# Second attention of a two-block gated transformer: where VectorE makes its two versions of the keys, and how the rows are quantised

**Profile.** How to read it: one execution, slowest core, us unless ns; L and a number is a source line. 1 busy time by engine, 2 the same in 40 slices (tenths; PEclk the granted TensorE clock), 3 DMA queues, 4 the chain that set the end, 5 groups by cost and what they waited for, 6 DMA issues and landing times.

```text
span 3233.2 us, 135957 instructions
## 1 busy us (share of the span) xinstructions
PE 3119.3 (96%) x58670; PEld 1889.6 (58%) x58692; DVE 2849.0 (88%) x3130; ACT 2491.6 (77%) x4821; POOL 2617.6 (81%) x1419
## 2 busy tenths in 40 slices
PE   7988999999999999999999999999999999998997
PEld 3334666666666666666666666666666666664554
DVE  6888899999999999989999999999988999955888
ACT  6877987777777777777777777777777777767896
POOL 1228899999899999899999989999989899953677
PEclk9998999999999999999999999999999999999998
DMA  3002444434444344443444444444434443340000
GB/s 99 1 1 74 128 122 126 122 115 126 130 125 128 111 125 125 123 128 118 118 121 129 124 126 120 124 122 127 123 116 120 120 125 115 118 152 1 2 12 18
DMA packets 237001, 336.38 MB, mean 104 GB/s; under 512 B 39926, under 2 KB 161140, under 8 KB 236020
## 3 DMA queue, kind: packets, MB, share of 16 engines
q1 hardware_dynamic: 236404, 327.69, 34.3%
HBM read 124.14 MB, written 102.76 MB: 70 GB/s over the span
## 4 chain that ended last, share of the span: by engine, by line
PE 85%; ACT 6%; issue 4%; DVE 3%; POOL 2%; DMA 0%; SPq 0%; POOLq 0%; ACTq 0%; DVEq 0%
PE psum L853 30%; PE psum L924 11%; PE psum L910 9%; PE psum L883 8%; PE psum L951 8%; PE psum L865 6%; PE psum L962 4%; ACT x_expo L422 2%; PE psum L941 2%; PE psum L933 2%; ACT x_expo L1871 1%; PE psum L1696 1%; PE psum L1706 1%; ACT f_probs L1113 1%; DVE x_negmax L516 1%
## 5 line engine op out<-in xcount | busy, mean ns | idle before, releaser
L1451 POOL TENSOR_TENSOR f_rotated<-f_times_cos,f_times_sin 128x1024 f32<-128x1024 f32 x384 | 909.0, 2367 | 2.9 <-DVE f_times_sin L1275 2.8
L1459 POOL TENSOR_TENSOR f_rotated<-f_rotated,f_rnorm 128x1024 f32<-128x1024 f32 x384 | 725.7, 1907 | 13.2 <-ACT f_rnorm L1093 12.8
L1102 ACT COPY f_qkT<-psum 128x1024 f32<-128x1024 f32 x384 | 369.7, 1015 | 377.4 <-PE psum L865 377.3
L1274 DVE TENSOR_TENSOR f_times_cos<-psum,f_rot 128x1024 f32<-128x1024 f32 x384 | 469.6, 1223 | 156.3 <-ACT f_squares L1079 154.0
L1443 POOL TENSOR_TENSOR f_probs<-f_probs,f_rowsum 128x1024 f32<-128x1024 f32 x192 | 365.4, 1903 | 255.8 <-DVE f_rowsum L1312 254.3
L853 PE MATMUL psum<-w_qkv,f_xs 128*128 128x512 f32 x1152 | 530.8, 605 | 6.6 <-ACT f_qkT L1102 2.7
L1079 ACT ACTIVATE f_squares<-psum 128x1024 f32<-128x1024 f32 x384 | 393.5, 1025 | 174.3 <-PE psum L853 173.1
L853 PE MATMUL psum<-w_next,f_xs 128*128 128x512 f32 x1152 | 522.7, 597 | 2.2 <-issue 2.2
L1275 DVE TENSOR_TENSOR f_times_sin<-psum,f_rot 128x1024 f32<-128x1024 f32 x384 | 466.2, 1214 | 0.0
L1282 DVE TENSOR_REDUCE f_sumsq<-f_squares 128x16 f32<-128x1024 f32 x384 | 454.7, 1185 | 0.5 <-issue 0.5
L853 PEld LDWEIGHTS psum<-w_qkv,f_xs 128*128 128x128 f32 x1152 | 217.1, 193 | 267.0 <-issue 256.2
(11 more groups left out here) (186 smaller groups left out, 5686.7 us busy)
## 6 DMA issues: line engine op xcount, KB each, us to landing
f_v_moved<-f_v SPq DMA_DIRECT2D x768, 128.0 KB
turned_blocks<-w_qkv SPq DMA_DIRECT2D x192, 512.0 KB, 2.6
f_probsT<-turned_blocks SPq DMA_DIRECT2D x768, 128.0 KB
w_qkv<-in_l_wqkv SPq DMA_DIRECT2D x36, 128.0 KB, 3.5
w_next<-in_l_wqkv SPq DMA_DIRECT2D x36, 128.0 KB, 2.5
w_o<-in_l_wo SPq DMA_DIRECT2D x6, 512.0 KB, 4.2
w_qkv<-in_ctxT SPq DMA_DIRECT2D x1, 2048.0 KB, 8.8
w<-in_l_w SPq DMA_DIRECT2D x6, 341.0 KB
```

The lines of the kernel that those rows point to most:

```text
L1102: act.copy(qkT[u % 2][:, part].rearrange("p t (j n) -> p j t n", j=2), pair(("qT", "kT")[part], u).rearrange("p (j t n) -> p j t n", j=2, ...
L1274: dve.tensor_tensor(by_half(times_cos[part][:, :]), halves(taken), table(0), ALU.mult)
L1451: pool.tensor_tensor(rotated[u % 2][:, part].rearrange("p h d -> p (h d)"), times_cos[part][:, :], times_sin[part][:, :], ALU.add).then_in ...
L1459: pool.tensor_tensor(rt, rt, rnorm[u % 2][:, part * H:(part + 1) * H].unsqueeze(2).broadcast_to([P, H, HD]), ALU.mult).then_inc(normalised ...
```

**Starting point.**

- median of 3 runs: 3236.7 us (3235.17 to 3243.94)
- the profiled execution, its own time: 3235.06 us
- its span: 3233.2 us, granted clock 0.989
- busy over the span: PE 96%, DVE 88%, POOL 81%, ACT 77%
- second attention with the quantised layer: from about 2920 us to the end
- VectorE's key versions (L2005): 16 calls, 759 to 811 ns each
- products by the inverse scale (L2072): 32 calls of 128x128, 233 to 1994 ns, median 277 ns
- L2072 of the last chunk, two calls at 3227.18 us: 0.74 us
- L2079 of the last chunk: 0.29 us

**Computes.**

```python
# second attention: 16 heads of 8, queries from layernorm(x), keys and values from ctx_1024
scores = einsum('bhqd,bhkd->bhqk', Qh, Kh) / sqrt(8)
attn = softmax(scores - max(scores));  attn = clip(attn, 1e-12, None);  attn = attn / sum(attn)
x = x + tanh(g_xattn[1]) * ((attn @ Vh) @ Wo.T + bo)
# quantised layer on xn = layernorm(x), by rows of 128
x_scale = maximum(max(abs(xn), axis=-1), 1e-6) / 127
x_q = clip(round(xn / x_scale), -128, 127).astype(int8)
x = x + tanh(g_ffn[1]) * ((x_q @ weight_q.T) * x_scale * weight_scale + bias)
```

**Modification.** VectorE makes both of its key versions ahead of the row maxima of the next step's first half, where the second version came after the maxima and the inversion of the sums. In the quantisation, up to four products of 128x128 by a scale of each partition, each adding the rounding constant, become one product of two tensors of 128x512, the second of them the inverse scales repeated along the row. The rounding constant is added in the second operation and subtracted in the third, both of which were there before.

```diff
@@ quantise
                     size = len(chunk(g))
-                    for n in range(size):
-                        q = dve.tensor_scalar(c[:, n, :], c[:, n, :], inv[g % 2][:, n:n + 1], ROUND, ALU.mult, ALU.add)
-                    q.then_inc(quantised, 1)
+                    dve.tensor_tensor(c[:, 0:size, :], c[:, 0:size, :], inv[g % 2][:, 0:size].unsqueeze(2).broadcast_to([P, size, D]),
+                                      ALU.mult).then_inc(quantised, 1)
                     dve.wait_ge(quantised, 3 * g + SCALED)
-                    dve.tensor_scalar(c[:, 0:size, :], c[:, 0:size, :], ROUND, 127.0, ALU.subtract, ALU.min).then_inc(quantised, 1)
+                    dve.tensor_scalar(c[:, 0:size, :], c[:, 0:size, :], ROUND, ROUND + 127.0, ALU.add, ALU.min).then_inc(quantised, 1)
                     dve.wait_ge(quantised, 3 * g + ROUNDED)
                     if g >= 2:
                         dve.wait_ge(steps_turned, g - 1)
-                    dve.tensor_scalar(steps[g % 2][:, 0:size, :], c[:, 0:size, :], -128.0, None, ALU.max).then_inc(quantised, 1)
+                    dve.tensor_scalar(steps[g % 2][:, 0:size, :], c[:, 0:size, :], ROUND, -128.0, ALU.subtract, ALU.max).then_inc(quantised, 1)
@@ VectorE's order in a step
                     clip_weights(step - 1, 1)
                     bias_k(step + 3, 0)
+                    bias_k(step + 3, 1)
                     row_maxima(step + 1, 0)
                     invert(step, 1)
-                    bias_k(step + 3, 1)
```

**Effect.** New time over old: 0.9954, so close to no change.

The changed kernel took 3220.95 us (median of 6, 3218.54 to 3225.96) beside 3238.34 us (median of 6) for the kernel before: a ratio of 0.9954, 95% interval 0.9943 to 0.9965, which is 14.9 us less (11 to 18). The profiled execution took 3225.96 us, the longest of the six.

What follows compares the result with a forecast made beforehand. The prediction took both edits to act through VectorE's order in the last tenth of the span. From 3236.7 us it subtracted 4.5 for the keys and 1 for the end chunks: 3231.2 us, between 3227.0 and 3236.0.

Steps and rivals of the forecast that it cites:

- ScalarE's wait for VectorE's second version: Keys, second attention: the second version ends over a microsecond earlier, so ScalarE's wait, 6.7 us in 6 groups, goes.
- two thirds of the 6.7 us: Keys: 4.5 us of ScalarE's removed wait is kept, since ScalarE's order and the exponentials stay and other waits grow.
- the maxima, half a microsecond later: Row maxima behind the keys: move back some 0.55 us at no cost, as ScalarE asks over two microseconds on.
- the quantisation within the steps: Five chunks in the steps: no gain, as VectorE's second operation waits for GpSimd instead.
- The sum: Quantisation in the steps: 0.65 + 1.90 + 0.43 ends where 2.53 + 0.04 + 0.43 ended, within 0.1 us.
- the four chunks at the end: Quantisation at the end, where GpSimd is less in the way: perhaps 1 us gained together.
- late products of GpSimd: Counter-case: late weight products and maxima hold up TensorE, 0.5 us each, 6 us, giving 3243 us; slower had chance 0.02.
- the discount: Keys: only about two thirds of the 6.7 us counted, 4.5 us, because other waits grow.

Runs made afterwards that it cites:

- the first comparison: The full change (key order and one-product quantisation) against the kernel before: 3220.95 us beside 3238.34 us, ratio 0.9954.
- the second: The same full change measured once more against the kernel before: 3223.52 us beside 3234.82 us, ratio 0.9965 (0.9951 to 0.9978).
- the two parts alone: Against the kernel before: only the keys' order changed, 3229.94 us, ratio 0.9981; only the quantisation made one product, 3235.23 us, ratio 0.9994.

**Why the prediction was wrong.**

The main cause of the gain is the order of the keys. ScalarE's two versions no longer wait for VectorE's second one, they leave the shared bank of PSUM earlier, and TensorE, which wants that bank for the next turned weights, waits 0.52 us in place of 1.38 in a usual group of four sequences. The reordering alone took 0.9981 of the time before (0.9970 to 0.9992; 3229.94 us beside 3236.31). With ScalarE held back by a wait in the otherwise changed kernel the gain was gone (3238.3 us beside 3236.31), and in the groups where the clock stayed up it was gone by just the length of TensorE's wait (1.75 us, the group 1.23 us longer). About 8 of the 11 us by which the traces' stage shrank belong to it.

What the prediction said, point by point:

- That ScalarE's wait for VectorE's second version, and TensorE's behind it, would go: right, though TensorE kept 0.52 us of its own. ScalarE's 6.7 us in six groups (2.98 us in the first, 0.75 in each of five) became 1.1 us in one. The 6.7 us left out a seventh wait, 1.17 us in the second group, which went as well, so 6.8 us went in all.
- That two thirds of the 6.7 us, 4.5 us, would be kept, since other waits would grow: this is the step that failed. In the steady groups nothing grew: the step became 0.86 us shorter for a ScalarE wait of 0.75. (The other 0.11 us is nearly all in ScalarE's rows: its versions now start 0.09 us ahead of the end of the record before them.) TensorE had waited 1.38 us there, longer than the 0.75 us, so the whole of it could pass on, and no row called for a discount. Only the first and the last group kept less than they lost, 1.1 to 1.3 us for 1.9 and 0.57 for 0.74. All seven groups together gave 8.0 us (1.07 + 2.85 + 4.05), 6.4 us without the clock.
- What the prediction did not have at all is the clock, 1.56 of those 8.0 us. In the second group the granted clock was 0.50 for 3.4 us behind TensorE's wait in all three traces with the old order, and 1.00 in all four with the new order and ScalarE not held back.
- That the maxima, half a microsecond later, would cost nothing: right. The next step's maxima came 0.4 us later against the steps around them, and by the following ones it had been won back with the 0.86 us on top.
- That the quantisation within the steps would gain nothing, since GpSimd's product of 1.90 us would hold VectorE's second operation in place of the four first ones: right in mechanism, wrong by a small term, and this is the second step that failed. The second operation took 2.00 us for 0.43, and with the quantisation moved ahead of GpSimd's product it took 0.43 again. But 0.31 to 0.39 us stayed at each of five, 1.65 us in all. Before, nearly a microsecond of VectorE's work lay behind the end of GpSimd's product (the last two of the four small products, then the second operation: 3070.40 less 3069.46 us); after, 0.3 us did (3065.99 less 3065.70), while GpSimd's product took 0.33 us longer. The sum had laid the whole 0.43 us behind GpSimd's end, and had GpSimd start only when all of the 0.65 us were over.
- That the four chunks at the end would give 1 us: 1.3 us, in the full change and with the quantisation alone. Most of it sits in one chunk of four sequences, where four calls of together 2.09 us, the last of them 1.27 us long beside a product of GpSimd, became one of 0.68.
- That late products of GpSimd could hold up TensorE and make it slower: it did not happen. TensorE's next turn waited for VectorE, not for GpSimd, and that wait fell from 0.50 to 0.19 us.

The prediction had 5.5 us and the traces show 11.0. The 5.5 us between are 1.9 for the discount (6.4 against 4.5), 1.6 for the clock, 1.65 for the quantisations in the steps and 0.3 for the chunks at the end. The terms as measured, 8.0, 1.65 and 1.3, are 10.9 us, which from 3236.7 is 3225.8 us, already below the low end of the range (3227.0); without the clock it would be 3227.4, just inside.

The runs differ by more than the traces: the first comparison gave 14.9 us (11 to 18) and the second 11.3, while the two parts alone gave 6.1 and 1.9 us, with intervals several microseconds wide. The clock of whole runs bears on this. In ten further runs of the kernel before, 3228.36 us came with a granted clock of 0.991 and 3241.33 us with 0.987; over all runs it is some 2 to 3 us for each 0.001. The changed kernel's eleven runs average 0.9903, forty runs of the kernel before 0.9885, and the ten with the keys' order alone 0.9884. By this estimate a higher clock makes up some 4 to 5 us of the changed kernel's lead, and the traces place only the 1.56 us of the second group. Where the rest lies, and whether the change brings it about or chance does, is left open; the stage began anywhere from 2932.8 to 2938.4 us in eight traces, behind the same instructions.

The Trainium skill, "SBUF — State Buffer", section "SBUF: two separate sides", says that GpSimd and VectorE share one pair of ports under an exclusive lock, which an operation of VectorE in a two-port mode, or one with two inputs in SBUF, holds or waits for as a whole. Within the steps the traces agree: whichever came first kept the other out (GpSimd's product 2.23 us in place of 1.90, VectorE's scalar operation 2.00 in place of 0.43). In the chunks at the end they do not: there VectorE's product began 0.30 us behind a GpSimd operation by a scalar and still took 0.68 us, while that GpSimd operation took 1.63 us for its usual 0.79. The measurement decides here: a GpSimd operation of that kind did not keep VectorE out for its whole length.

**What to carry to other kernels.**

Price a removed wait at the engine that sets the pace: here ScalarE's wait was 0.75 us a group, TensorE's wait behind it was 1.38 us and so could give all of it back, and the group became 0.86 us shorter. A discount for "other waits" needs a row that shows one. When one buffer is read by two engines in turn, order the first reader's work so that the second can start, even if a more urgent-looking instruction moves back. Before trading several small VectorE operations for a big one beside a busy GpSimd, look where GpSimd's operation ends: here the wait moved to VectorE's next operation, and moving the whole group ahead of what starts GpSimd was worth four times as much (about 1.26 us kept for 0.31).

**What was not expected of the hardware.**

In some places a wait of TensorE of 1.4 us went with a cost above itself. In the three traces with the old order the granted clock was 0.50 (1.2 GHz) for 3.4 us behind the wait of the second group, where TensorE had stood still for 1.38 or 1.39 us, and the same 32 products that mix the weights took 1.94 us for 1.08. That was worth 1.56 us there. With the wait stretched to 1.9 and 2.0 us in two groups the clock was down for 6.8 us, and these groups were 4.6 and 4.7 us longer, where the wait alone accounts for about 1.4 to 1.5. In other groups with the same wait the clock stayed at 1.00, and with ScalarE held back it stayed up in the second group as well; what decides between them these traces do not show. Nor does every slow stretch lie behind the keys: at the start of the stage, at about 2943 us, the clock was down for 6.8 us before the change and for 10.2 us after it. That the wait brings the clock down is therefore borne out by the counts, 6 of 24 groups where ScalarE's keys come late and 0 of 24 where they come early, and not shown for each case.
